# Denominators and output projections of two heads together in the next pair's steps, and q's square sums on ScalarE

## The chip, the cores and the metric

The kernel runs on all 8 cores of one Trainium2 chip. Each core has half of the rows of one of four sequences. No core writes to another; a core's inputs are its sequence (its own half of the rows first) and all weights. The metric is the device time of one launch in microseconds, on the slowest core.

## What is computed

An attention block with many query heads and one key/value head, followed by a gated feed-forward block, both with a residual and a normalization behind:

```python
# x: (4, 1024, 256), 16 heads of 128, one k and one v for all heads
xn = layernorm(x) * g_norm
q = l2norm((xn @ Wq) * 16) * sqrt(16)        # per head
k = l2norm(k) * sqrt(16)                     # k, v = split(xn @ Wkv)
attn = softmax(q @ k.T)
out = layernorm(concat_heads(attn @ v) @ Wout) * g_out
x = layernorm(x + out)
h = silu(x @ Wg * s_gate) * (x @ Wu * s_up)  # int8 weights
x = layernorm(x + h @ Wd * s_down)
```

All of it is float32. A core has 512 query rows and 1024 keys.

## The kernel before, in words

**Precision.** Matrix products are made in three passes: each factor is held as a rounded part "hi" and the rest "lo", and hi·lo, lo·hi and hi·hi are added up (`PASSES`). So every matrix that goes into a product is first copied to hi (ScalarE, "evac" or "split") and then subtracted to lo (VectorE).

**Units.** A head's scores are 1024 keys by 512 queries, worked in 4 *units* of two key tiles each (128x1024 numbers). A unit n goes through: `scores(n)` on TensorE (6 matmuls of 512 columns into `ps_s`, two buffers), `exps(n)` on ScalarE (two activations of 128x1024: p in float32 and p_hi), `p_split(n)` on VectorE (p_lo), `second(n)` on TensorE (6 matmuls, p times v, into `ps_out`). VectorE also adds the p of a head's four units (`sum_first_units`, `sum_unit`) and folds the sum (`sum_fold`), GpSimd splits it to hi and lo (`p_sum_split`), and one matmul with a matrix of ones (`denominators`) gives the softmax denominators.

**Pairs and steps.** Heads go in 8 pairs. A pair has 8 steps (`STEPS`), one unit each. The loop over pairs k = 0 to 5 is written out for every engine on its own with the same tables of steps (`AT_...`), and the last pairs are written out by hand (SPLIT = 3 heads are cut in two halves of the queries). In step s TensorE does `scores(8k + s + 2)` and `second(8k + s)`; ScalarE and VectorE do `exps` and `p_split` of unit 8k + s + 2 (`AHEAD` = 2). Each engine takes its instructions strictly in the written order, and waits on semaphores counted up by the others.

**Work between the units of pair k**, which is what the change touches:

- q of pair k+1. In step 0 TensorE runs `q_project(k + 1)`, 24 matmuls of 256 columns into `ps_aux`. ScalarE's `q_evac` squares it (`q_sq`, 128x1024) and copies it (`q32`). VectorE's `q_norm_sum` adds up the squares per row and head (128x1024 to 128x8), GpSimd's `q_rsqrt` makes the reciprocal root, ScalarE's `q_scale` scales q (four activations of 128x128 per head, in steps 1 and 2), VectorE's `q_turn` and DMAs transpose it, and it is split into `qT`.
- The output of head e (item e). ScalarE and VectorE split the product p times v (`out_split`). `denominators(e)` writes 64 columns of `ps_aux`; `den_inverse(e)` on VectorE masks, sums and inverts them (three small instructions). `project(e)`, 12 matmuls of 256 columns, writes all of `ps_aux`, and `y_add(e)` on VectorE (four instructions of 128x256) adds it, divided by the denominators, to `acc_y`.

`ps_aux` is one buffer of 1024 columns for all of these. So they take turns: q_project, its evacuation, denominators, their masking, project, y_add, and so on. TensorE waits for `y_added` before it writes over a projection. Before the change, pair k did item 2k-1 in steps 1 (denominators) and 2 (project, y_add), and item 2k in steps 4 and 6.

In what follows Q is q_project, S and V with a step's number are scores and second of that step, and a pair's times are counted from the start of its Q. The trace names L1074 (Q), L1100 (S), L1124 (V), L1133 (denominators), L1144 (project); on VectorE L658 (q_norm_sum), L686 (p_split), L721 to L727 (den_inverse), L738 (y_add); on ScalarE L467 and L472 (q_evac), L502 and L503 (exps), L479 (q_scale).

## Time and profile before

| | us |
|---|---|
| median of 3 runs (293.25 to 294.49) | 294.26 |
| the profiled execution, its own time | 292.82 |
| its span, slowest core (5) | 291.0 |
| spans of the 8 cores | 290.0 to 291.0 |

The profile's page for the slowest core:

| engine | busy us | share of the span |
|---|---|---|
| TensorE matmuls | 272.3 | 94% |
| VectorE | 271.1 | 93% |
| ScalarE | 201.6 | 69% |
| GpSimd | 48.1 | 17% |

Half of the chain that ended last lies on VectorE, a fifth on TensorE. The granted TensorE clock is at the upper level in nearly the whole run (0.999 on the mean of this core). The starts of the loop's pairs, read from the first matmul of each Q, are 27.19, 54.72, 84.12, 113.52, 142.91 and 172.33 us, and the hand-written end begins with the Q at 201.74.

To read it: the "x" of a row is how many instructions it stands for, and the square brackets at its end give the idle time in front of it and what ended that. An instruction's duration is longer than the distance to the next one's start where the two overlap, so distances between starts are what adds up.

### The profile page before, as it was taken

Reading aid. Unit: us, or ns where it says so; the run is one execution under the profiler, and the core shown is the slowest. Engines: PE = TensorE matmul, PEld = TensorE weight load, DVE = VectorE, ACT = ScalarE, POOL = GpSimd, SP = SyncE. Lnnn points to the kernel's source line nnn. Section 1 sums busy time; section 2 is a strip of 40 time slices with the busy share of each in tenths; the row PEclk is TensorE's granted clock in tenths of the full one; section 3 lists DMA queues with packets and bytes.
Section 4 is the critical chain, followed back from the end, with each engine's and each line's share of the span. In section 5 each row is a group of like instructions: output and inputs, shape, how many; then the busy total and the mean of one; then the engine's idle time right before and its main releaser. Section 6 shows DMA issues by size and latency. Waiting matters only on the chain.

```text
span 291.0 us, 4538 instructions; the slowest of 8 cores (290.0 to 291.0 us)
## 1 busy us (share of the span) xinstructions
PE 272.3 (94%) x1600; PEld 237.3 (82%) x1600; DVE 271.1 (93%) x448; ACT 201.6 (69%) x299; POOL 48.1 (17%) x97
## 2 busy tenths in 40 slices
PE   6799999999989998999899989998999999899991
PEld 4678888788878887888788878887899999799891
DVE  5898999989998999899989998999899999999794
ACT  1486998498869887988788858885748653525560
POOL 3372210120012001200120012001203100402022
PEclk9999999999999999999999999999999999999999
DMA  6671211011102110211021101110000000000011
GB/s 144 152 158 55 72 39 36 12 63 36 36 2 70 39 36 2 75 36 36 2 72 36 39 1 36 36 39 0 0 2 0 2 1 2 0 0 2 0 39 36
DMA packets 16935, 10.53 MB, mean 36 GB/s; under 512 B 4624, under 2 KB 16400, under 8 KB 16912
## 3 DMA queue, kind: packets, MB, share of 16 engines
q1 hardware_dynamic: 16640, 10.24, 13.6%
q8 instruction: 13, 0.21, 0.3%
q14 instruction: 10, 0.08, 0.1%
q10 hardware_dynamic: 272, 0.00, 0.1%
HBM read 6.56 MB, written 0.52 MB: 24 GB/s over the span
## 4 chain that ended last, share of the span: by engine, by line
DVE 50%; PE 20%; issue 17%; ACT 8%; DMA 2%; POOL 1%; DVEq 0%; SPq 0%; POOLq 0%
DVE p_lo L686 11%; DVE sum_a L697 10%; DVE acc_y L738 7%; PE ps_aux L1074 6%; PE ps_s L1218 3%; DVE q_turns L664 3%; DVE sum_a L692 3%; ACT p L502 2%; DMA wq_raw<-in_L_attn_Wq_dram 2%; ACT p_hi L503 2%; PE ps_out L1124 2%; PE ps_s L1100 2%; DVE oT_lo L731 2%; DVE sum_b L887 2%; DVE wq_lo L712 1%
## 5 line engine op out<-in xcount | busy, mean ns | idle before, releaser
L502 ACT ACTIVATE p<-ps_s 128x1024 f32<-128x1024 f32 x60 | 61.8, 1030 | 29.8 <-PE ps_s L1100 29.7
L686 DVE TENSOR_TENSOR p_lo<-p,p_hi 128x1024 fp32r<-128x1024 f32 x60 | 72.6, 1211 | 4.6 <-ACT p_hi L503 4.6
L503 ACT ACTIVATE p_hi<-ps_s 128x1024 fp32r<-128x1024 f32 x60 | 61.7, 1029 | 0.0
L1100 PE MATMUL ps_s<-qT_lo,kT_hi 128*128 128x512 f32 (+1 forms) x152 | 54.6, 359 | 0.2 <-DVE qT_lo L680 0.2
L1100 PE MATMUL ps_s<-qT_hi,kT_lo 128*128 128x512 f32 (+1 forms) x152 | 54.3, 357 | 0.0
L1100 PE MATMUL ps_s<-qT_hi,kT_hi 128*128 128x512 f32 (+1 forms) x152 | 54.2, 357 | 0.0
L1124 PE MATMUL ps_out<-p_hi,v_lo 128*128 128x512 f32 (+1 forms) x136 | 51.4, 378 | 0.0
L1124 PE MATMUL ps_out<-p_lo,v_hi 128*128 128x512 f32 (+1 forms) x136 | 50.1, 368 | 0.0
L1124 PE MATMUL ps_out<-p_hi,v_hi 128*128 128x512 f32 (+1 forms) x136 | 49.9, 367 | 0.0
L1100 PEld LDWEIGHTS ps_s<-qT_lo,kT_hi 128*128 128x128 f32 x152 | 28.6, 188 | 5.1 <-DVE qT_lo L680 0.6
L386 POOL CAST p_sum_hl<-p_sum 128x32 fp32r<-128x32 f32 x19 | 9.0, 475 | 143.3 <-DVE p_sum L703 143.3
L1100 PEld LDWEIGHTS ps_s<-qT_hi,kT_hi 128*128 128x128 f32 x152 | 28.6, 188 | 4.4
L1100 PEld LDWEIGHTS ps_s<-qT_hi,kT_lo 128*128 128x128 f32 x152 | 28.7, 189 | 4.2
L697 DVE TENSOR_TENSOR sum_a<-sum_a,p 128x1024 f32<-128x1024 f32 x26 | 31.3, 1204 | 0.0
L1124 PEld LDWEIGHTS ps_out<-p_lo,v_hi 128*128 128x128 f32 x136 | 25.6, 188 | 4.5
L1124 PEld LDWEIGHTS ps_out<-p_hi,v_lo 128*128 128x128 f32 x136 | 25.6, 188 | 3.7
L1124 PEld LDWEIGHTS ps_out<-p_hi,v_hi 128*128 128x128 f32 x136 | 25.7, 189 | 3.5
L738 DVE SCALAR_TENSOR_TENSOR acc_y<-ps_aux,rden,acc_y 128x256 f32<-128x256 f32 x58 | 23.9, 470 | 0.0
L1074 PE MATMUL ps_aux<-wq_lo,xnT_hi 128*128 128x256 f32 x56 | 16.5, 295 | 5.9 <-DVE acc_y L738 5.2
L1074 PEld LDWEIGHTS ps_aux<-wq_lo,xnT_hi 128*128 128x128 f32 x56 | 10.7, 190 | 8.6 <-DVE acc_y L738 7.3
L1144 PE MATMUL ps_aux<-wo_lo,oT_hi 128*128 128x256 f32 x62 | 17.6, 284 | 0.0
L1144 PE MATMUL ps_aux<-wo_hi,oT_hi 128*128 128x256 f32 x62 | 17.4, 281 | 0.0
(175 smaller groups left out, 576.1 us busy)
## 6 DMA issues: line engine op xcount, KB each, us to landing
qT<-q_turns SPq DMA_DIRECT2D x48, 64.0 KB, 2.1
wq_raw<-in_L_attn_Wq_dram SPq DMA_DIRECT2D x8, 256.0 KB, 3.9
wo_raw<-in_L_attn_Wout_dram SPq DMA_DIRECT2D x8, 256.0 KB, 3.1
x_own<-in_L_attn_x_dram SPq DMA_DIRECT2D x2, 256.0 KB, 3.8
x_other<-in_L_attn_x_dram SPq DMA_DIRECT2D x2, 256.0 KB, 5.1
out_dram<-y SPq DMA_DIRECT2D x4, 128.0 KB, 1.8
...
```

The source lines that it names most:

```text
L386: nc.gpsimd.tensor_copy(p_sum_hl[e % 2][:, 0, :], p_sum[e % 2][:, :]).then_inc(p_sum_hi, 1)
L502: act.activation(p32[n % NB][:, :], ps_s[n % 2][:, :], ACT.Exp, scale=SCALE)
L503: act.activation(p_hi[n % NB][:, :], ps_s[n % 2][:, :], ACT.Exp, scale=SCALE).then_inc(p_done, 1)
L664: nc.vector.transpose(turned(hd), q_blocks(hd)).then_inc(q_turned, 1)
L686: nc.vector.tensor_tensor(p_lo[n % NB][:, :], p32[n % NB][:, :], p_hi[n % NB][:, :], ALU.subtract).then_inc(p_lo_done, 1)
L692: nc.vector.tensor_tensor(sum_a[:, :], p32[0][:, :], p32[1][:, :], ALU.add).then_inc(a_done, 1)
L697: nc.vector.tensor_tensor(sum_a[:, :], sum_a[:, :], p32[j][:, :], ALU.add).then_inc(a_done, 1)
L738: return nc.vector.scalar_tensor_tensor(out=acc_y[:, t, :], in0=ps, scalar=r, in1=acc_y[:, t, :], op0=ALU.mult, op1=ALU.add)
L1074: ins = pe.matmul(ps[:, t * 2 * DH:(t + 1) * 2 * DH], xnT[a][:, c, t * P:(t + 1) * P], wq[k % 2][w][:, c, :], start=(c == 0 and m == 0), s ...
L1100: ins = pe.matmul(ps_s[n % 2][:, j * (W // per):(j + 1) * (W // per)], kT[a][:, (j0 + j) * P:(j0 + j + 1) * P], qT[k % 2][w][:, hd, q], st ...
L1124: ins = pe.matmul(ps_out[:, q], v[a][:, t, :], (p_hi, p_lo)[w][n % NB][:, j * (W // per):(j + 1) * (W // per)], start=(t == 0 and m == 0), ...
L1144: ins = pe.matmul(y_ps(e)[:, i * D:(i + 1) * D], oT[e % 2][a][:, t * P:(t + 1) * P], wo[k % 2][w][:, hd, :], start=(m == 0), stop=(m == 2))
```

## The change

Two edits, both in the loop over the pairs.

**Items in pairs.** The denominators of both heads of pair k-1 come from one matmul of 128 columns in step 1 of pair k (`pair_denominators`), with one set of three VectorE instructions of double width (`pair_inverses`). The projections of these two heads follow in steps 2 and 3, and their y_add in VectorE's steps 2 and 4. Pair 0 has none of this. Pair 5 (`LAST_PAIR`) does three items: its own first head still goes through denominators in step 5 and project and y_add in step 6.

**Square sums on ScalarE.** For k of 1 and more `q_evac` has only the copy; `q_square_sums` then makes four squaring activations of 128x128 per head, each of which also writes out its sum over the row (`accum_out`). Head 0's four stand ahead of the step's `exps`, head 1's four behind. VectorE's `q_norm_sum` is gone from there. `q_rsqrt` works per head (128x4 twice, where it was 128x8 once). In the hand-written end all eight stand ahead of the `exps`, and VectorE's `q_norm` is two instructions.

```diff
-    AT_Q, AT_DEN_ODD, AT_Y_ODD, AT_DEN_EVEN, AT_Y_EVEN = 0, 1, 2, 4, 6
+    AT_Q, AT_DEN, AT_Y, AT_Y_ADD, AT_LAST_DEN, AT_LAST_Y = 0, 1, (2, 3), (2, 4), 5, 6
...
-        p_sum_hl = [sb(f"p_sum_hl{i}", [P, 2, B], F32R) for i in range(2)]
-        den_own = sb("den_own", [P, 2 * B], F32)
+        p_sum_hl = sb("p_sum_hl", [P, 2, 2, B], F32R)
+        den_own = sb("den_own", [P, 4 * B], F32)
...
             def q_rsqrt(k, hd=1):
                 pool.wait_ge(q_sum, q_step(k, hd))
-                n = NT if k else HT
-                nc.gpsimd.tensor_tensor(q_sums(sumsq_eps, k, hd), q_sums(sumsq, k, hd), q_eps[:, 0:n], ALU.add).then_inc(q_eps_added, 1)
+                if k >= 2:
+                    pool.wait_ge(q_scaled, 2 * (k - 2) + hd + 1)
+                nc.gpsimd.tensor_tensor(q_sums(sumsq_eps, k, hd), q_sums(sumsq, k, hd), q_eps[:, 0:HT], ALU.add).then_inc(q_eps_added, 1)
...
             for k in range(PAIRS - 1):
-                q_rsqrt(k + 1)
+                for hd in range(2):
+                    q_rsqrt(k + 1, hd)
...
-                for hd in range(1 if k else 2):
+                for hd in range(0 if k else 2):
                     act.activation(q_units(q_sq, k, hd), q_units(ps, k, hd), ACT.Square).then_inc(q_squared, 1)
...
+            def q_square_sums(k, hd):
+                act.wait_ge(q_copied, k + 1)
+                for t in range(HT):
+                    u = 2 * t + hd
+                    ins = act.activation(q_sq[:, u * DH:(u + 1) * DH], q32[:, u * DH:(u + 1) * DH], ACT.Square, accum_out=sumsq[:, u:u + 1])
+                ins.then_inc(q_sum, 1)
...
                     if s == AT_Q:
                         q_evac(k + 1, ps_aux)
+                        q_square_sums(k + 1, 0)
...
                     exps(n)
+                    if s == AT_Q:
+                        q_square_sums(k + 1, 1)
...
             q_evac(k + 1, ps_aux)
+            for hd in range(2):
+                q_square_sums(k + 1, hd)
             exps(n + 2)
...
+            def pair_inverses(k):
+
+                dve.wait_ge(den_mm, 2 * k + 2)
+                nc.vector.tensor_tensor(den_own[:, :].rearrange("p (b a) -> p b a", a=QUADS), den_ps(2 * k, 2).rearrange("p (b a) -> p b a", a=QUADS),
+                                        quad_of[:, :].unsqueeze(1).broadcast_to((P, 4 * B // QUADS, QUADS)), ALU.mult).then_inc(den_masked, 2)
+                dve.wait_ge(den_masked, 2 * k + 2)
+                nc.vector.tensor_reduce(den[:, :, :], den_own[:, :].rearrange("p (h x t a) -> p h t x a", h=2, t=HT, a=QUADS),
+                                        AX.XY, ALU.add).then_inc(den_sum, 2)
+                dve.wait_ge(den_sum, 2 * k + 2)
+                nc.vector.reciprocal(rden[:, :, :], den[:, :, :]).then_inc(den_inv, 2)
...
-                        q_norm_sum(k + 1)
-                    if s == 1 and k >= 1:
-                        den_inverse(2 * k - 1)
-                    if s == 2 and k >= 1:
-                        y_add(2 * k - 1)
+                    if s == AT_DEN and k >= 1:
+                        pair_inverses(k - 1)
+                    if s in AT_Y_ADD and k >= 1:
+                        y_add(2 * (k - 1) + AT_Y_ADD.index(s))
...
-                    if s == AT_Y_EVEN:
+                    if s == AT_LAST_Y and k == LAST_PAIR:
                         y_add(2 * k)
...
-                    if s == AT_DEN_EVEN:
+                    if s == AT_LAST_DEN and k == LAST_PAIR:
                         den_inverse(2 * k)
...
-            q_norm_sum(k + 1)
             p_split(n + 2)
-            q_norm(k + 1)
+            for hd in range(2):
+                q_norm(k + 1, hd)
...
+            def pair_denominators(k):
+
+                pe.wait_ge(p_sum_lo, 2 * k + 2)
+                pe.wait_ge(same_row_made, 1)
+                pe.matmul(den_ps(2 * k, 2), same_row[:, :, :].rearrange("p a r -> p (a r)"), p_sum_hl[:, :, :, :].rearrange("p h s b -> p (h s b)"),
+                          start=True, stop=True).then_inc(den_mm, 2)
...
                     if s == AT_Q:
                         if k >= 1:
-                            pe.wait_ge(y_added, 2 * k - 1)
+                            pe.wait_ge(y_added, 2 * k - 2)
...
-                    if s == AT_DEN_ODD and k >= 1:
+                    if s == AT_DEN and k >= 1:
                         pe.wait_ge(q_copied, k + 2)
-                        denominators(2 * k - 1)
-                    if s == AT_Y_ODD and k >= 1:
-                        project(2 * k - 1)
-                    if s == AT_DEN_EVEN:
-                        if k >= 1:
-                            pe.wait_ge(y_added, 2 * k)
-                        else:
-                            pe.wait_ge(q_copied, k + 2)
+                        pair_denominators(k - 1)
+                    if s in AT_Y and k >= 1:
+                        e = 2 * (k - 1) + AT_Y.index(s)
+                        pe.wait_ge(y_added, e)
+                        project(e)
+                    if s == AT_LAST_DEN and k == LAST_PAIR:
+                        pe.wait_ge(y_added, 2 * k)
                         denominators(2 * k)
-                    if s == AT_Y_EVEN:
-                        pe.wait_ge(den_masked, 2 * k + 1)
+                    if s == AT_LAST_Y and k == LAST_PAIR:
                         project(2 * k)
                     second(n)
```

**Where it stands in the order, TensorE.** Steps 2 to 4 of a pair, the first instruction of each block with the semaphores that it waits for. Before: scores, project of item 2k-1, second, then scores, second, scores, and the denominators of item 2k.

```order
L1100 MATMUL ps_s<-qT_lo,kT_hi 128x512 [waits p_done,qt_lo]
...
L1144 MATMUL ps_aux<-wo_lo,oT_hi 128x256 [waits den_masked,wo_lo,ot_lo]
...
L1124 MATMUL ps_out<-p_hi,v_lo 128x512 [waits p_lo_done]
...
L1100 MATMUL ps_s<-qT_lo,kT_hi 128x512 [waits p_done]
...
L1133 MATMUL ps_aux<-p_sum_hl,same_row 128x64 [waits p_sum_lo,y_added]
```

After, from step 1 on: one matmul for both heads' denominators, then a projection in step 2 and another in step 3, each with `y_added` among its waits.

```order
L1160 MATMUL ps_aux<-p_sum_hl,same_row 128x128 [waits p_sum_lo,same_row_made,q_copied]
...
L1122 MATMUL ps_s<-qT_lo,kT_hi 128x512 [waits p_done,qt_lo]
...
L1171 MATMUL ps_aux<-wo_lo,oT_hi 128x256 [waits wo_lo,den_masked,ot_lo,y_added]
...
L1146 MATMUL ps_out<-p_hi,v_lo 128x512 [waits p_lo_done]
...
L1122 MATMUL ps_s<-qT_lo,kT_hi 128x512 [waits p_done]
...
L1171 MATMUL ps_aux<-wo_lo,oT_hi 128x256 [waits wo_lo,den_masked,ot_lo,y_added]
```

The second projection stands directly behind S3, and the `y_added` that it waits for is raised by the y_add of the first one.

**VectorE, steps 0 to 2 of a pair.** Before, from the split of the last output on:

```order
L731 TENSOR_TENSOR oT_lo<-ps_out,oT_hi 128x512 [waits ot_hi]
L658 TENSOR_REDUCE sumsq<-q_sq 128x8 [waits q_rnorm,q_squared]
L686 TENSOR_TENSOR p_lo<-p_2,p_hi 128x1024 [waits pv_mm,p_done]
L697 TENSOR_TENSOR sum_a<-sum_a,p_2 128x1024 [waits a_done]
L721 TENSOR_TENSOR den_own<-ps_aux,quad_of 128x64 [waits den_mm]
L724 TENSOR_REDUCE den<-den_own 128x4 [waits den_masked]
L727 RECIPROCAL rden<-den 128x4 [waits den_sum]
L686 TENSOR_TENSOR p_lo<-p_3,p_hi 128x1024 [waits pv_mm,p_done]
L664 STREAM_TRANSPOSE q_turns<-q 128x512 [waits qt_moved0,q_scaled]
L697 TENSOR_TENSOR sum_a<-sum_a,p_3 128x1024 [waits a_done]
L703 TENSOR_REDUCE p_sum<-sum_a 128x32 [waits p_sum_lo,a_done]
L738 SCALAR_TENSOR_TENSOR acc_y<-ps_aux,rden,acc_y 128x256 [waits y_added,den_inv,y_mm]
```

After:

```order
L754 TENSOR_TENSOR oT_lo<-ps_out,oT_hi 128x512 [waits ot_hi]
L698 TENSOR_TENSOR p_lo<-p_2,p_hi 128x1024 [waits pv_mm,p_done]
L709 TENSOR_TENSOR sum_a<-sum_a,p_2 128x1024 [waits a_done]
L733 TENSOR_TENSOR den_own<-ps_aux,quad_of 128x128 [waits den_mm]
L736 TENSOR_REDUCE den<-den_own 128x8 [waits den_masked]
L739 RECIPROCAL rden<-den 128x8 [waits den_sum]
L698 TENSOR_TENSOR p_lo<-p_3,p_hi 128x1024 [waits pv_mm,p_done]
L677 STREAM_TRANSPOSE q_turns<-q 128x512 [waits qt_moved0,q_scaled]
L709 TENSOR_TENSOR sum_a<-sum_a,p_3 128x1024 [waits a_done]
L715 TENSOR_REDUCE p_sum<-sum_a 128x32 [waits p_sum_lo,a_done]
L761 SCALAR_TENSOR_TENSOR acc_y<-ps_aux,rden,acc_y 128x256 [waits y_added,den_inv,y_mm]
```

The reduction is gone and the three small instructions are wider; between `p_split` of step 0 and the y_add the order is the same, but the item that this y_add closes is now 2k-2 and not 2k-1.

**ScalarE, steps 0 and 1.** Before:

```order
L467 ACTIVATE q_sq<-ps_aux 128x1024 [waits q_turned,q_mm]
L472 ACTIVATE q<-ps_aux 128x1024
L502 ACTIVATE p_2<-ps_s 128x1024 [waits a_done,pv_mm,s_mm]
L503 ACTIVATE p_hi<-ps_s 128x1024
L502 ACTIVATE p_3<-ps_s 128x1024 [waits a_done,pv_mm,s_mm]
```

After:

```order
L475 ACTIVATE q<-ps_aux 128x1024 [waits q_turned,q_mm]
L481 ACTIVATE q_sq,sumsq<-q 128x128 [waits q_copied]
L481 ACTIVATE q_sq,sumsq<-q 128x128 x3
L512 ACTIVATE p_2<-ps_s 128x1024 [waits a_done,pv_mm,s_mm]
L513 ACTIVATE p_hi<-ps_s 128x1024
L481 ACTIVATE q_sq,sumsq<-q 128x128 [waits q_copied]
L481 ACTIVATE q_sq,sumsq<-q 128x128 x3
L512 ACTIVATE p_3<-ps_s 128x1024 [waits a_done,pv_mm,s_mm]
```

One large activation became eight small ones, four on each side of the exps of step 0.

## Rows read from the trace of the kernel before

**Rows 1.** Busy time by engine in the stretch of pair 3 (columns first).

```profile
core 5: us, PE busy (x) PEld busy (x) DVE busy (x) ACT busy (x) POOL busy (x), PEclk, DMA share, GB/s
113.52:142.91 29.39, 28.36 (x146) 23.89 (x146) 28.49 (x40) 24.38 (x35) 3.14 (x6) 1.00 0.14 37
```

**Rows 2.** Timeline of TensorE in pair 3: start, duration, instruction, idle before it.

```profile
113.52 0.39 PE L1074 MATMUL ps_aux<-wq_lo,xnT_hi 128*128 128x256 f32 x1 [1.04 <-DVE acc_y L738]
...
120.67 0.48 PE L1124 MATMUL ps_out<-p_hi,v_lo 128*128 128x512 f32 x1
...
123.53 0.28 PE L1144 MATMUL ps_aux<-wo_lo,oT_hi 128*128 128x256 f32 x1
...
124.95 0.39 PE L1124 MATMUL ps_out<-p_hi,v_lo 128*128 128x512 f32 x1
...
126.34 0.39 PE L1100 MATMUL ps_s<-qT_lo,kT_hi 128*128 128x512 f32 x1
...
127.73 0.39 PE L1124 MATMUL ps_out<-p_hi,v_lo 128*128 128x512 f32 x1
...
140.34 0.39 PE L1124 MATMUL ps_out<-p_hi,v_lo 128*128 128x512 f32 x1
...
142.91 0.39 PE L1074 MATMUL ps_aux<-wq_lo,xnT_hi 128*128 128x256 f32 x1 [1.04 <-DVE acc_y L738]
```

**Rows 3.** Timeline of VectorE in pair 3, steps 0 to 2 and the pair's end.

```profile
118.59 1.21 DVE L658 TENSOR_REDUCE sumsq<-q_sq 128x8 f32<-128x1024 f32 x1
120.49 1.23 DVE L686 TENSOR_TENSOR p_lo<-p,p_hi 128x1024 fp32r<-128x1024 f32 x1 [0.69 <-ACT p_hi L503]
...
122.77 0.22 DVE L721 TENSOR_TENSOR den_own<-ps_aux,quad_of 128x64 f32<-128x64 f32 x1
...
123.37 1.21 DVE L686 TENSOR_TENSOR p_lo<-p,p_hi 128x1024 fp32r<-128x1024 f32 x1
124.50 0.70 DVE L664 STREAM_TRANSPOSE q_turns<-q 128x512 f32<-128x512 f32 x1
...
127.51 1.62 DVE L738 SCALAR_TENSOR_TENSOR acc_y<-ps_aux,rden,acc_y 128x256 f32<-128x256 f32 x4
...
141.21 1.65 DVE L738 SCALAR_TENSOR_TENSOR acc_y<-ps_aux,rden,acc_y 128x256 f32<-128x256 f32 x4
```

**Rows 4.** Timeline of ScalarE in pair 3, steps 0 and 1.

```profile
116.69 1.03 ACT L467 ACTIVATE q_sq<-ps_aux 128x1024 f32<-128x1024 f32 x1 [1.66 <-PE ps_aux L1074]
117.61 1.02 ACT L472 ACTIVATE q<-ps_aux 128x1024 f32<-128x1024 f32 x1
118.51 1.03 ACT L502 ACTIVATE p<-ps_s 128x1024 f32<-128x1024 f32 x1
...
122.67 1.27 ACT L479 ACTIVATE q<-q,rnorm 128x128 f32<-128x128 f32 x4
```

**Rows 5.** Groups of small ScalarE instructions: count, busy us, mean ns, idle before.

```profile
L583 ACT ACTIVATE h_hi<-h 128x256 fp32r<-128x256 f32 x15 | 6.2, 413 | 4.2 <-DVE h L961 4.2
...
L573 ACT ACTIVATE silu_out<-half_neg 128x1 f32<-128x1 f32 x1 | 0.2, 203 | 0.0
```

**Rows 6.** Timelines of TensorE and VectorE in pair 0.

```profile
52.48 0.39 PE L1124 MATMUL ps_out<-p_hi,v_lo 128*128 128x512 f32 x1
...
54.72 0.38 PE L1074 MATMUL ps_aux<-wq_lo,xnT_hi 128*128 128x256 f32 x1 [0.70 <-DVE acc_y L737]
...
36.73 1.22 DVE L686 TENSOR_TENSOR p_lo<-p,p_hi 128x1024 fp32r<-128x1024 f32 x1
...
40.88 1.18 DVE L686 TENSOR_TENSOR p_lo<-p,p_hi 128x1024 fp32r<-128x1024 f32 x1
```

**Rows 7.** Timeline of VectorE where the hand-written end begins.

```profile
208.71 1.23 DVE L686 TENSOR_TENSOR p_lo<-p,p_hi 128x1024 fp32r<-128x1024 f32 x1 [0.69 <-ACT p_hi L503]
210.05 1.23 DVE L675 TENSOR_TENSOR q<-q,rnorm 128x1024 f32<-128x1024 f32 x1
211.19 0.22 DVE L721 TENSOR_TENSOR den_own<-ps_aux,quad_of 128x64 f32<-128x64 f32 x1
```

More of the change, by code:

```diff
@@ L213, in units_done, with den_ps @@
             return UH * (e + 1) if e < WHOLE else LAST + 2 * (e - WHOLE + 1)
-        def den_ps(e):
+        def den_ps(e, count=1):
             start = 0 if e < WHOLE else OWN
-            return ps_aux[:, start:start + 2 * B]
+            return ps_aux[:, start:start + count * 2 * B]
+        LAST_PAIR = PAIRS - 3
         def y_ps(e):
@@ L243, in q_step @@
         def q_step(k, hd=1):
-            return hd + 1 if k == 0 else k + 2
+            return 2 * k + hd + 1
         def q_sums(of, k, hd):
-            return of[:, :] if k else of[:, :].rearrange("p (t h) -> p h t", h=2)[:, hd]
+            return of[:, :].rearrange("p (t h) -> p h t", h=2)[:, hd]
         def by_pe(k):
@@ L270, in q_units @@
         def q_units(of, k, hd):
-            return (of[:, :].rearrange("p (n d) -> p n d", d=DH) if k else
-                    of[:, :].rearrange("p (t h d) -> p h t d", h=2, d=DH)[:, hd])
+            return of[:, :].rearrange("p (t h d) -> p h t d", h=2, d=DH)[:, hd]
         def down_out(t):
@@ L673, in q_norm @@
                 dve.wait_ge(q_copied, k + 1)
-                n = NT if k else HT
                 nc.vector.tensor_tensor(q_units(q32, k, hd), q_units(q32, k, hd),
-                                        q_sums(rnorm, k, hd).unsqueeze(2).broadcast_to((P, n, DH)), ALU.mult).then_inc(q_normed, 1)
+                                        q_sums(rnorm, k, hd).unsqueeze(2).broadcast_to((P, HT, DH)), ALU.mult).then_inc(q_normed, 1)
             def qt_split(k, hd, ps):
@@ L720, in den_inverse @@
                 ts = tiles(e)
-                nc.vector.tensor_tensor(den_own[:, :].rearrange("p (b a) -> p b a", a=QUADS), den_ps(e).rearrange("p (b a) -> p b a", a=QUADS),
+                nc.vector.tensor_tensor(den_own[:, 0:2 * B].rearrange("p (b a) -> p b a", a=QUADS), den_ps(e).rearrange("p (b a) -> p b a", a=QUADS),
                                         quad_of[:, :].unsqueeze(1).broadcast_to((P, 2 * B // QUADS, QUADS)), ALU.mult).then_inc(den_masked, 1)
                 dve.wait_ge(den_masked, e + 1)
-                nc.vector.tensor_reduce(den[:, e % 2, ts.start:ts.stop], den_own[:, :].rearrange("p (x t a) -> p t x a", t=len(ts), a=QUADS),
+                nc.vector.tensor_reduce(den[:, e % 2, ts.start:ts.stop], den_own[:, 0:2 * B].rearrange("p (x t a) -> p t x a", t=len(ts), a=QUADS),
                                         AX.XY, ALU.add).then_inc(den_sum, 1)
@@ L1078, in q_transpose @@
             def q_transpose(k, hd, ps):
-                pe.wait_ge(q_normed, hd + 1 if k == 0 else 3)
+                pe.wait_ge(q_normed, hd + 1 if k == 0 else hd + 3)
                 for t in range(HT):
@@ L1130, in denominators @@
                 pe.wait_ge(p_sum_lo, e + 1)
-                if e == 0:
-                    pe.wait_ge(same_row_made, 1)
-                pe.matmul(den_ps(e), same_row[:, :, :].rearrange("p a r -> p (a r)"), p_sum_hl[e % 2][:, :, :].rearrange("p s b -> p (s b)"),
+                pe.matmul(den_ps(e), same_row[:, :, :].rearrange("p a r -> p (a r)"), p_sum_hl[:, e % 2, :, :].rearrange("p s b -> p (s b)"),
                           start=True, stop=True).then_inc(den_mm, 1)
+            def pair_denominators(k):
[3 more added lines that the diff above has]
+                          start=True, stop=True).then_inc(den_mm, 2)
             def project(e):
```

10 lines of the change are left out of this document (4 added, 6 removed).

## The prediction, as it was made before the change was run

> **What bounds the kernel now.** I read the busy table first: in pair 3 TensorE has 28.36 us of matmuls in 29.39, VectorE 28.49, ScalarE 24.38 [rows 1]. With two engines that full, shares don't tell who waits for whom, so the timelines decide. TensorE has one wait in a pair: Q starts only when VectorE's y_add of item 2k is done [rows 2]. V7 starts at 140.34 and takes 1.39 (as 124.95 to 126.34), so TensorE is ready at 141.73 and begins at 142.91: 1.18 us lost, 28.21 of work. VectorE too has one wait, 0.69 us in front of the p_split of step 0, which ScalarE's exps hold up [rows 3]. So the period is a loop: Q, its evacuation on ScalarE, exps, p_split at 6.97 us behind the start of Q (120.49 - 113.52), then 22.4 us of VectorE without a gap to the end of y_add at 142.86, then Q. The same 29.4 stands between the starts of pairs 1 to 5 and the end; pair 0 has 27.53.
>
> **VectorE's relief.** Gone per pair: the reduction (1.21, but it lies ahead of the 0.69 wait and is thus not in the loop), one set of den_inverse (122.77 to 123.37 = 0.60), and y_add of item 2k moves from the end of the pair to its middle. Wider denominators cost 0.07 more in each of two instructions (1024 against 512 columns cost about 0.53 us more on VectorE: 1.21 to 0.68, so 64 cost 0.07), 0.14 in all. VectorE then needs some 27.1 us of work in a pair. It is no longer the bound.
>
> **TensorE's floor.** One denominators matmul less saves 0.12 (0.03, and the V behind it takes 1.48 where others take 1.39), its double width costs 0.03 at most: 28.1 us. If nothing else waited, a pair would take 28.1 and gain 1.3.
>
> **The new wait.** The second projection stands behind S3, just where V3 stood: everything ahead of it is as before (Q, S0, V0, S1, denominators, V1, S2, one projection, V2, S3). So TensorE wants it at 127.73 - 113.52 = 14.21. It must wait for y_add of item 2k-2, which stands in VectorE's order where the old one did, at 127.51 to 129.13, 13.99 to 15.61 behind the start of Q [rows 2, 3]. That was harmless: the old reader of this y_add was the denominators matmul 2.8 us later. Now it holds TensorE, and behind the waiting matmul are V3, S4 and all that follows; nobody can fill the gap, since TensorE keeps its order. And this y_add is tied to Q by the loop above, so VectorE's relief doesn't move it: VectorE only idles longer in front of the p_split of step 0, which ScalarE gates.
>
> **The price of the squares, c from start to start.** The trace before has no activation that writes a sum. From below: 128x256 from SBUF takes 413 ns [rows 5], 128 fewer columns cost 0.11 less (128x1024 takes 0.41 more than 128x512, so 0.08 to 0.11), and neighbours overlap by about 0.12 (1.03 against 0.91 between the starts of q_sq and the copy [rows 4]): 0.19 us, with the sum for nothing. The four scaled copies of the same size take 1.27 together, with the next instruction 1.17 behind their start: 0.29 each [rows 4]. If writing the sum out is an operation of its own, the nearest row is the 128x1 activation, 203 ns [rows 5], less the overlap 0.08, or in full: c = 0.28 or 0.39. I take 0.29, and 0.19 and 0.39 as the ends.
> The Trainium skill, "ScalarE: Activation LUTs", section "What ACT_TABLE_LOAD costs", gives an activation with immediate operands 186 ns plus 0.833 ns per column and an overlap of 93 ns, thus 0.20 us here, and the sum below would be about +2.2 us by it. Its 93 ns more for a pointer operand agree with the scaled copies, 0.29 by the trace.
>
> **ScalarE in step 0.** Before, q_sq starts at 3.17 and exps at 4.99. After: the copy 1.02, 0.04 for handing its result to the squares (VectorE's rows show that gap between dependent instructions), 4c, so exps starts 4c - 0.76 later: 0.40 for c = 0.29. p_split and all behind it move by that. The other four squares stand ahead of the exps of step 1, which begins at 6.04 + 8c = 8.36, so p_hi is ready at 10.31; VectorE comes to the p_split of step 1 at 6.97 + 0.40 + 2.88 + 0.14 = 10.39. Just met. The q_turn behind it needs q_scale, ready at 8.36 + 1.83 + 1.27 = 11.46, wanted at 11.52: just met. GpSimd's two chains have over 2 us of room. For c above 0.3 both become waits, and each ns of c then counts eight times.
>
> **The sum.**
> - Pairs 1 to 4: y_add ends at 15.61 + 0.40 + 0.14 = 16.15, the projection starts 0.05 later (as Q does now), 1.99 late. Period 28.11 + 1.99 = 30.10 against 29.39: +0.71 each, +2.84.
> - Pair 0: project and denominators leave (1.42, as 123.53 to 124.95 [rows 2], and 0.12), and the wait for y_add (54.72 - 52.48 - 1.39 = 0.85) [rows 6]: -2.39. But the squares put the p_split of step 1 from 36.73 to 37.81, that of step 2 from 40.88 to 41.96, and V4 (wanted at 42.59) must wait for its end, 43.14, and the handover: +0.60. Together -1.79.
> - Pair 5: its own floor grows by the third projection and denominators, 1.54; the same 1.99; and project of item 10 waits 0.66 for the masking, because its denominators stand only one V and one S ahead and VectorE has a p_split in front that waits for exps. 28.11 + 1.54 + 1.99 + 0.66 = 32.30 against 29.41: +2.89.
> - The end: all eight squares stand ahead of exps, so p_split moves from 208.71 by 8c - 0.76 = 1.56, and the q_norm behind it had a wait of 0.19 (208.71 + 1.15 to 210.05) that takes up as much, while its two halves cost 0.06 more than the whole: +1.43 [rows 7]. VectorE has next to no gap from there to 260 us, so it stays.
>
> -1.79 + 2.84 + 2.89 + 1.43 = +5.4 us. On the span of 291.0 that is 296.4; with the 1.82 outside the span 298.2 for an execution like the profiled one, and the median of the runs lies 1.44 above that one: **299.6 us**. With c = 0.19: -2.39 + 4 x 0.31 + 2.48 + 0.63 = +2.0, 296.2. With c = 0.39: -0.98 + 4 x 1.48 + 3.65 + 2.23 = +10.8, 305.1.
>
> **Rival 1, faster: the relief counts and the wait doesn't come.** VectorE is the fullest engine and ScalarE has 5 us to spare in a pair [rows 1]. If y_add of item 2k-2 ended by 14.16, TensorE would run at its floor: -1.28 x 4, -2.39, +0.2 in pair 5 and +0.6 at the end, -6.7, **287.6 us**. It decides at 2.0 us less than the 16.15 above. Against it: 1.45 of these are already in the trace before, whatever the squares cost. 9%.
> The Trainium skill, "Perfetto Trace Analysis", section "Optimizing Scalar/DVE Operations", speaks for this rival: where VectorE is saturated, moving work to ScalarE may make sense; the same section speaks against small activations, as each pays its overhead again. The trace agrees that VectorE is saturated, but shows the removed reduction in front of a wait.
>
> **Rival 2, no change.** The gain of pair 0 and of the wait at Q balances the new one if this is 1.2 us and not 2.0, that is, if y_add ends at 15.4, before even the cheapest squares allow it; it would take exps earlier than my handover and c. 293 to 295.7: 9%.
>
> **Rival 3, dear squares.** If writing out a sum costs more than a whole small activation (c = 0.5), the q_turn waits for q_scale, the stall is 3.6 us, and the sum about +17: 311 us. 7%.
>
> **How the numbers follow.** The forecast's mechanism with c from 0.19 to 0.39 (296.2 to 305.1) has 75%. The range of 294.5 to 305.5 takes in a part of rival 2 and leaves out rivals 1 and 3, some 20%. A measurement of this kernel tells 0.5% (1.5 us) from no change; all of the forecast's cases lie beyond it: slower 0.82, same 0.09, faster 0.09.
>
> **What would show it.** Right: no wait at Q in pairs 1 to 4 (and the end), but one of about 2 us in front of the second projection, released by y_add's line; starts of Q 30.1 apart; VectorE idle for about 2.8 us ahead of the p_split of step 0; pair 0 shorter by 1.8; squares 0.29 apart. Wrong: a projection that starts right behind S3, or Q still waiting; squares at 0.2 or 0.4 move the size, not the sign. If the first projection or V3 waited instead, ScalarE would have become the bound.

## The result, and the profile after

The changed kernel takes 305.77 us (median of 4 runs, 304.18 to 307.16), the kernel before 293.91 in runs beside it: a ratio of 1.039, with an interval of 1.034 to 1.045. It is slower, as forecast, but by 11.9 us where 5.4 were forecast, and 0.3 us beyond the upper end of the range. The profiled execution took 306.12 us.

The head of the profile of after, for its slowest core, which is core 5 again: span, busy times, the granted clock in 40 slices, the chain that ended last by engine, and the costliest group.

```profile
span 304.3 us, 4651 instructions; the slowest of 8 cores (300.0 to 304.3 us)
PE 279.3 (92%) x1595; PEld 240.9 (79%) x1595; DVE 263.0 (86%) x427; ACT 211.9 (70%) x404; POOL 62.5 (21%) x111
PEclk9999999997999799999999999899999999999997
PE 32%; DVE 29%; ACT 18%; issue 15%; DMA 2%; POOL 2%; SPq 1%; DVEq 0%; POOLq 0%; ACTq 0%
L698 DVE TENSOR_TENSOR p_lo<-p,p_hi 128x1024 fp32r<-128x1024 f32 x60 | 72.8, 1215 | 25.3 <-ACT p_hi L513 25.1
```

VectorE has 8 us less to do than before and TensorE five matmuls less, yet TensorE is busy for 7 us more. Three slices inside the run show a dip of the granted clock (7, 7 and 8 in the third line). So two things have to be read: where TensorE waits, and what happens to its clock.

**The wait.** Timeline of TensorE in pair 3, as [rows 2] of before; the last line is the start of the next pair.

```profile
118.30 0.28 PE L1096 MATMUL ps_aux<-wq_lo,xnT_hi 128*128 128x256 f32 x1
...
132.37 0.40 PE L1122 MATMUL ps_s<-qT_hi,kT_hi 128*128 128x512 f32 x1
134.60 0.38 PE L1171 MATMUL ps_aux<-wo_lo,oT_hi 128*128 128x256 f32 x1 [1.83 <-DVE acc_y L761]
134.82 0.28 PE L1171 MATMUL ps_aux<-wo_hi,oT_lo 128*128 128x256 f32 x1
...
148.58 0.28 PE L1096 MATMUL ps_aux<-wq_lo,xnT_hi 128*128 128x256 f32 x1
```

Q no longer waits. The only wait of the pair stands in front of the second projection, released by y_add: 134.60 less 132.37 is 2.23, of which one matmul's distance is 0.23, so 2.0 us are lost. The bracket gives 1.83 for the same wait, since it counts the idle time from the modelled end of the matmul ahead. Where waits of several kernels are compared below, it is by this bracket figure, called idle time; what is lost is some 0.17 more. The pair takes 30.28.

**VectorE** in the same pair, as [rows 3]:

```profile
125.61 1.23 DVE L698 TENSOR_TENSOR p_lo<-p,p_hi 128x1024 fp32r<-128x1024 f32 x1 [2.55 <-ACT p_hi L513]
...
127.89 0.28 DVE L733 TENSOR_TENSOR den_own<-ps_aux,quad_of 128x128 f32<-128x128 f32 x1
128.28 0.29 DVE L736 TENSOR_REDUCE den<-den_own 128x8 f32<-128x128 f32 x1
128.67 0.20 DVE L739 RECIPROCAL rden<-den 128x8 f32<-128x8 f32 x1
128.79 1.21 DVE L698 TENSOR_TENSOR p_lo<-p,p_hi 128x1024 fp32r<-128x1024 f32 x1
...
132.93 1.62 DVE L761 SCALAR_TENSOR_TENSOR acc_y<-ps_aux,rden,acc_y 128x256 f32<-128x256 f32 x4
```

The time of the reduction is now idle time in front of the p_split of step 0 (2.55, where 0.69 stood in [rows 3]). This p_split still waits for ScalarE's exps, and they come 0.34 later: it starts 7.31 behind the start of Q (125.61 - 118.30), where it was 6.97. The three inverses take 0.90 from start to start (128.79 - 127.89), 0.30 more than before.

**ScalarE** in the same pair, as [rows 4]: the copy and the first two squares.

```profile
121.39 1.06 ACT L475 ACTIVATE q<-ps_aux 128x1024 f32<-128x1024 f32 x1
122.48 0.31 ACT L481 ACTIVATE q_sq<-q 128x128 f32<-128x128 f32 x1
122.69 0.19 ACT L481 ACTIVATION_READ_ACCUMULATOR q_sq<-q 128x1 f32 x1
122.79 0.30 ACT L481 ACTIVATE q_sq<-q 128x128 f32<-128x128 f32 x1
...
123.67 1.00 ACT L512 ACTIVATE p<-ps_s 128x1024 f32<-128x1024 f32 x1
```

Each square is followed by an instruction of its own that writes the sum out. The four take 1.19 (122.48 to 123.67), 0.30 each: c is as forecast.

**The clock.** Pair 2 of the same core takes 31.79, 1.5 more than pair 3, in the same order of work and with the same wait. Its timeline from the wait on:

```profile
102.80 0.39 PE L1171 MATMUL ps_aux<-wo_lo,oT_hi 128*128 128x256 f32 x1 [1.83 <-DVE acc_y L761]
103.02 0.28 PE L1171 MATMUL ps_aux<-wo_hi,oT_lo 128*128 128x256 f32 x1
103.14 0.32 PE L1171 MATMUL ps_aux<-wo_hi,oT_hi 128*128 128x256 f32 x1
103.25 0.41 PE L1171 MATMUL ps_aux<-wo_lo,oT_hi 128*128 128x256 f32 x1
103.46 0.42 PE L1171 MATMUL ps_aux<-wo_hi,oT_lo 128*128 128x256 f32 x1
...
103.89 0.41 PE L1171 MATMUL ps_aux<-wo_lo,oT_hi 128*128 128x256 f32 x1
104.10 0.41 PE L1171 MATMUL ps_aux<-wo_hi,oT_lo 128*128 128x256 f32 x1
...
105.17 0.63 PE L1146 MATMUL ps_out<-p_hi,v_lo 128*128 128x512 f32 x1
```

The second and third matmul stand 0.12 and 0.11 in front of the next one; from 103.25 on, half a microsecond after the wait, matmuls of 256 columns stand 0.21 apart. The granted clock in the 2.4 us behind the wait, pair 2 and then pair 3:

```profile
core 5: us, PE busy (x) PEld busy (x) DVE busy (x) ACT busy (x) POOL busy (x), PEclk, DMA share, GB/s
102.80:105.20 2.40, 2.40 (x13) 2.40 (x14) 2.40 (x3) 0.14 (x1) 0.00 (x0) 0.59 0.00 0
134.60:137.00 2.40, 2.40 (x16) 2.24 (x17) 2.40 (x3) 0.14 (x1) 0.00 (x0) 1.00 0.00 0
```

0.59 on the mean means that most of the stretch ran at the lower level (1.2 GHz), against all of it at the upper (2.4 GHz) in pair 3. In pair 5 of this core the clock is down from the first matmul behind the wait on, which lasts 0.58 in place of 0.39:

```profile
195.44 0.58 PE L1171 MATMUL ps_aux<-wo_lo,oT_hi 128*128 128x256 f32 x1 [2.23 <-DVE acc_y L761]
```

A fall costs some 1.55 us. The lengths of pairs 1 to 5 fall into two groups with nothing between: 30.3 or 31.8 to 31.9, and for pair 5, which has one item more, 33.0 or 34.4 to 34.6. Of the 40 such pairs of the 8 cores 17 are of the long kind, one to three on each core. Core 0 has one and the shortest span (300.0); core 5 has three and the longest (304.3). Core 1 has three as well and 302.3: it came to its pair 0 1.4 us earlier and was through it 0.6 us faster.

**The account on core 5**, whose span grew by 13.3 us:

| | measured | forecast |
|---|---|---|
| ahead of pair 0 | +0.2 | 0 |
| pair 0 | -0.2 | -1.8 |
| pairs 1 to 4 | +2.4, +2.4, +0.9, +0.9 | +0.7 each |
| pair 5 | +5.1 | +2.9 |
| end | +1.7 | +1.4 |

Three falls of the clock make 4.7 of the 7.9 us that were missing on this core, pair 0 another 1.6. The rest is in small amounts: 0.13 to 0.17 in each of pairs 1 to 4 (the second projection starts at 16.30 instead of 16.20 behind the start of Q, and what follows takes 13.97 instead of 13.90), 0.7 in pair 5, 0.2 ahead of pair 0 and 0.3 at the end. Over the 8 cores pair 0 is 0.2 to 0.8 shorter than before, at the median 0.6.

### The profile page after: what moved, and what is told of

It is laid out like the page before. It is cut to its first block, busy times and chain, and to the rows that moved or that the text cites. A ratio compares the mean times of both kernels' runs of the same rounds, so it can differ in the third digit from the quotient of the medians.

```text
span 304.3 us, 4651 instructions; the slowest of 8 cores (300.0 to 304.3 us)
## 1 busy us (share of the span) xinstructions
PE 279.3 (92%) x1595; PEld 240.9 (79%) x1595; DVE 263.0 (86%) x427; ACT 211.9 (70%) x404; POOL 62.5 (21%) x111
## 4 chain that ended last, share of the span: by engine, by line
PE 32%; DVE 29%; ACT 18%; issue 15%; DMA 2%; POOL 2%; SPq 1%; DVEq 0%; POOLq 0%; ACTq 0%
PE ps_out L1146 9%; PE ps_s L1122 7%; DVE sum_a L709 5%; ACT p_hi L513 4%; PE ps_aux L1171 4%; DVE acc_y L761 4%; ACT p L512 4%; DVE p_lo L698 4%; ACT q_sq L481 3%; PE ps_s L1243 3%; PE ps_aux L1096 3%; ACT q L475 2%; DVE sum_b L909 2%; DVE q_turns L677 1%; DMA x_own<-in_L_attn_x_dram 1%
## 5 line engine op out<-in xcount | busy, mean ns | idle before, releaser
L698 DVE TENSOR_TENSOR p_lo<-p,p_hi 128x1024 fp32r<-128x1024 f32 x60 | 72.8, 1215 | 25.3 <-ACT p_hi L513 25.1
L1146 PE MATMUL ps_out<-p_lo,v_hi 128*128 128x512 f32 (+1 forms) x136 | 50.8, 374 | 0.0
L1146 PE MATMUL ps_out<-p_hi,v_hi 128*128 128x512 f32 (+1 forms) x136 | 50.7, 373 | 0.0
L709 DVE TENSOR_TENSOR sum_a<-sum_a,p 128x1024 f32<-128x1024 f32 x26 | 31.4, 1209 | 0.0
L1171 PE MATMUL ps_aux<-wo_lo,oT_hi 128*128 128x256 f32 x62 | 19.6, 316 | 11.2 <-DVE acc_y L761 7.7
L519 ACT ACTIVATE oT_hi<-ps_out 128x512 fp32r<-128x512 f32 (+1 forms) x19 | 10.2, 537 | 24.2 <-PE ps_out L1146 20.5
L1171 PEld LDWEIGHTS ps_aux<-wo_lo,oT_hi 128*128 128x128 f32 x62 | 12.5, 202 | 15.5 <-DVE acc_y L761 9.5
L375 POOL TENSOR_TENSOR sumsq_eps<-sumsq,q_eps 128x4 f32<-128x4 f32 x16 | 9.3, 583 | 49.1 <-ACT q_sq L481 48.3
```

The source lines that it names most:

```text
L375: nc.gpsimd.tensor_tensor(q_sums(sumsq_eps, k, hd), q_sums(sumsq, k, hd), q_eps[:, 0:HT], ALU.add).then_inc(q_eps_added, 1)
L519: act.activation(oT[e % 2][0][:, columns(e)], ps_out[:, bank(e)], ACT.Copy).then_inc(ot_hi, 1)
L698: nc.vector.tensor_tensor(p_lo[n % NB][:, :], p32[n % NB][:, :], p_hi[n % NB][:, :], ALU.subtract).then_inc(p_lo_done, 1)
L709: nc.vector.tensor_tensor(sum_a[:, :], sum_a[:, :], p32[j][:, :], ALU.add).then_inc(a_done, 1)
L1146: ins = pe.matmul(ps_out[:, q], v[a][:, t, :], (p_hi, p_lo)[w][n % NB][:, j * (W // per):(j + 1) * (W // per)], start=(t == 0 and m == 0), ...
L1171: ins = pe.matmul(y_ps(e)[:, i * D:(i + 1) * D], oT[e % 2][a][:, t * P:(t + 1) * P], wo[k % 2][w][:, hd, :], start=(m == 0), stop=(m == 2))
```

## The experiments

Two theories of the missing part stood against each other. One: the wait is dearer than its length, because TensorE's clock falls behind it. The other: the falls come from elsewhere (the chip's load, the squares), and the wait costs 2.0 us.

### The two edits, each alone

`pairs_only` keeps the pair-wise denominators and projections and gives the squares back to VectorE.

```diff
-                        q_square_sums(k + 1, 0)
...
-                    if s == AT_Q:
-                        q_square_sums(k + 1, 1)
...
                             out_split(2 * k - 1)
+                        q_norm_sum(k + 1)
```

> The items in pairs as in the changed kernel, but q's squares as before (one large activation and the reduction on VectorE). Theory (the wait at the second projection is set by the loop from Q over exps and VectorE's order): exps of step 0 starts at 4.99 us behind Q again, so the wait at the second projection is 1.6 us instead of 2.0, starts of Q 29.9 apart where the clock stays up, pair 0 25.4 us long, pair 5 32.6, the end as before: span +3 us over the kernel before without any fall of the clock, and 1.55 us more for each pair in which the clock falls, so 297 to 302 us. Rival (the squares on ScalarE are the main cost): about as fast as before, 293 to 295, and no wait of more than 0.5 us at the second projection.

`squares_only` is the kernel before with the squares on ScalarE.

```diff
                         q_evac(k + 1, ps_aux)
+                        q_square_sums(k + 1, 0)
...
                     exps(n)
+                    if s == AT_Q:
+                        q_square_sums(k + 1, 1)
...
-                        q_norm_sum(k + 1)
```

> The kernel before with q's square sums on ScalarE as in the changed kernel, the items one by one as before. Theory (the reduction lay in front of a wait, so that its going frees nothing, while eight small activations hold up exps by 0.40 us): starts of Q 29.8 apart (29.4 before), pair 0 1.1 us longer, the end 1.4 us longer: +4.5 us, 298.5 us; more if the longer wait at Q (1.6 us) lets the clock fall. Rival (VectorE's busy time sets the period): 1.2 us less in each pair, 286 to 288 us.

Measured: 296.51 us for `pairs_only`, ratio 1.008 (1.005 to 1.011), just below the expected 297 to 302, and 299.31 for `squares_only`, ratio 1.019 (1.012 to 1.025), where 298.5 was expected. TensorE's wait in each, core 3 of `pairs_only` and then core 1 of `squares_only`, and VectorE's p_split of step 0 on that core:

```profile
129.13 0.39 PE L1169 MATMUL ps_aux<-wo_lo,oT_hi 128*128 128x256 f32 x1 [1.67 <-DVE acc_y L758]
```

```profile
115.86 0.39 PE L1083 MATMUL ps_aux<-wq_lo,xnT_hi 128*128 128x256 f32 x1 [1.21 <-DVE acc_y L748]
```

```profile
93.27 1.23 DVE L696 TENSOR_TENSOR p_lo<-p,p_hi 128x1024 fp32r<-128x1024 f32 x1 [2.22 <-ACT p_hi L511]
```

Moving the items alone already makes the new wait at the second projection; a pair takes 29.9. With the old order and new squares the old wait at Q stays and a pair takes 29.95: the reduction that left VectorE became idle time, 2.22 us of it (last line), and shortened nothing. In neither did the clock fall behind a wait in any of 40 pairs. Taken alone the edits cost 0.8 and 1.9%, 2.7% together, and the change as a whole 3.9%. The 1.2% between are 3.7 us, of the size of the falls; by the intervals of the three ratios this difference is uncertain by some 0.9%, so the traces carry the argument and not this sum. Of these three kernels only the one with both edits shows falls, and only in it does the idle time at the second projection reach 1.83; in `pairs_only` it is 1.61 to 1.67.

### The same wait with TensorE at work

`filler` is the changed kernel with eight matmuls of 512 columns and zero weights in front of the second projection's wait. They add zero to the running sum in `ps_out`. They fill the place where TensorE would idle, and nothing else waits for them. The zeros are set once, ahead of the loop.

```diff
                         e = 2 * (k - 1) + AT_Y.index(s)
+                        if s == AT_Y[1]:
+                            for _ in range(8):
+                                pe.matmul(ps_out[:, bank(2 * k)], zeros[:, :], kT[0][:, 0:OWN], start=False, stop=False)
                         pe.wait_ge(y_added, e)
```

> The changed kernel with eight matmuls of 512 columns with zeros as weights, added into the running sum, ahead of TensorE's wait in front of the second projection (they take 1.86 us; the result doesn't change). Theory (the granted clock falls because TensorE stands idle for 2 us): a wait of about 0.1 to 0.2 us is left, no pair shows a lower granted clock, each pair 1 to 4 takes 30.3 us on every core, and the slowest core loses 3 to 5 us less than the changed kernel: 301 to 302.5 us. Rival (the slow stretches come from something else in steps 3 and 4, such as y_add and the projection in one buffer): the same 30.3 or 31.8 us pairs as in the changed kernel, and 305 to 306 us.

Measured: 301.10 us, ratio 1.023 (1.019 to 1.027): work was added, and 4.7 us are gone. The added matmuls on core 7 (timeline), and the stretch behind them (windows):

```profile
159.57 2.03 PE L1222 MATMUL ps_out<-kT_hi,zeros 128*128 128x512 f32 x8
```

```profile
161.59:163.99 2.40, 2.40 (x18) 2.23 (x17) 2.40 (x3) 0.12 (x1) 0.00 (x0) 1.00 0.00 0
```

Pairs 1 to 4 take 30.27 to 30.34 on all cores and pair 5 takes 33.0; the long kind is gone, 0 of 40. The order, the squares and the moment at which the second projection starts are those of the changed kernel; what differs is that TensorE was not idle. The theory that the falls come from elsewhere is out. The spans, 297.5 to 299.2, are also what the forecast would have been for a wait that costs its length and a pair 0 as measured: 5.4 + 1.6 on 291.0 is 298.0.

### A longer wait without the squares

`pairs_delay` is `pairs_only` with one unused VectorE addition in front of each pair's first y_add, which makes the wait longer by a third of a microsecond.

```diff
+                    if s == AT_Y_ADD[0] and k >= 1:
+                        nc.vector.tensor_tensor(sum_b[:, 0:D], x_own[:, 0, :], x_own[:, 1, :], ALU.add)
                     if s in AT_Y_ADD and k >= 1:
```

> The kernel with the items in pairs and the squares as before, and one more VectorE addition of 128x256 (0.33 us from start to start, its result is not used) ahead of the first y_add of each pair, so that the wait at the second projection is 2.0 us as in the changed kernel, without any squares on ScalarE. Theory (the wait's length decides on the clock): the longer wait alone costs 5 x 0.33 = 1.7 us, and the granted clock falls again behind some of the waits (in the changed kernel 1 to 3 of 5 on a core, 1.55 us each), so the slowest core takes 3 to 5 us more on top: 300.5 to 303 us. Rival (the clock falls because of the squares on ScalarE or their timing): no fall, 298.2 us.

Measured: 301.13 us, ratio 1.023 (1.020 to 1.027), 4.6 above `pairs_only`. The expectation calls the wait equal to the changed kernel's, but its 2.0 us there is what is lost. By idle time `pairs_delay` has 1.94 to 2.00 at the second projection, 0.1 to 0.2 more than pairs 1 to 4 of the changed kernel (1.83 to 1.88). On core 1 the wait and the stretch behind it:

```profile
101.49 0.39 PE L1171 MATMUL ps_aux<-wo_lo,oT_hi 128*128 128x256 f32 x1 [1.99 <-DVE acc_y L758]
```

```profile
101.49:103.89 2.40, 2.40 (x12) 2.40 (x13) 2.40 (x3) 0.00 (x0) 0.00 (x0) 0.57 0.01 3
```

A normal pair takes 30.21, 0.3 more than in `pairs_only`. 13 of 40 pairs take some 1.55 more than that, with a lower clock behind the wait (0.57 in the row above). So the squares are not needed for the falls; a third of a microsecond more of wait was enough. Five pairs of 0.33 make 1.7 of the 4.6 us; the rest is two falls or so on the slowest core.

With every wait of over 1.6 us in the loops of all these kernels put in order of its idle time:

| idle time | where | falls |
|---|---|---|
| 1.61 to 1.69 | `pairs_only`, and pair 5 of the three kernels of the next sections | 0 of 64 |
| 1.83 to 1.88 | pairs 1 to 4 of the changed kernel | 14 of 32 |
| 1.94 to 2.00 | `pairs_delay` | 13 of 40 |
| 2.18 to 2.23 | pair 5 of the changed kernel | 3 of 8 |

None of the 64 waits of up to 1.69 us was followed by a fall, and 30 of the 80 from 1.83 us up were; among these a longer wait did not make falls more frequent.

### The wait taken away

`yadd_early` is the changed kernel with the first y_add moved from VectorE's step 2 to its step 1, ahead of the addition and the fold.

```diff
-                    if s in AT_Y_ADD and k >= 1:
-                        y_add(2 * (k - 1) + AT_Y_ADD.index(s))
+                    if s == AT_Y_ADD[1] and k >= 1:
+                        y_add(2 * k - 1)
...
                         q_turn(k + 1, AT_TURN.index(s))
+                    if s == 1 and k >= 1:
+                        y_add(2 * k - 2)
```

> The changed kernel with the first y_add of each pair moved on VectorE from step 2 to step 1, ahead of sum_unit and sum_fold (2.4 us earlier). Theory: the wait at the second projection is gone and with it the low clock, but Q then waits for wq_lo, which VectorE reaches only 29.4 us behind the last Q: pairs 1 to 4 29.4 us each, pair 5 about 31.4, pair 0 27.3, the end as in the changed kernel: 296 to 298.5 us. Rival (TensorE's floor decides as soon as the wait is gone): pairs of 28.3 us and 291 to 293 us.

Measured: 298.92 us, ratio 1.016 (1.011 to 1.021), 0.4 above the expected range, as pair 5 takes 32.7 and not 31.4. The wait at the second projection is gone, and no pair shows a fall of the clock. Pairs 1 to 4 take 29.57, since another wait took its place, as TensorE's timeline shows on core 2:

```profile
143.96 0.35 PE L1098 MATMUL ps_aux<-wq_lo,xnT_hi 128*128 128x256 f32 x1 [0.67 <-DVE wq_lo L724]
```

Q waits for the split of its own weights (`wq_split`), which VectorE makes in step 5, last of all behind the sum and the fold. That is the wait which pair 0 of the changed kernel has too (0.73, shown below), and which y_add had hidden before. `yadd_wq_early` moves the split ahead of the last sum of step 5 as well.

```diff
                     if s == UH + 1:
+                        wq_split(k + 2)
                         sum_unit(2 * k + 1, 3)
...
                         sum_fold(2 * k + 1)
-                        if k + 2 < PAIRS:
-                            wq_split(k + 2)
```

> The changed kernel with the first y_add in VectorE's step 1 and wq_split ahead of the last sum_unit and sum_fold of step 5 (2.9 us earlier). Theory: neither the second projection nor Q waits any more; what is left in pairs 1 to 4 is the 0.3 us wait of scores for qT_lo, so 28.6 us each, pair 5 30 to 31, pair 0 26.1, the end 1.6 us longer than before the change: 292 to 294.5 us. Rival (VectorE's order is full, and moving an instruction ahead only makes the next one late): pairs of 29.4 us, 297 to 299 us.

Measured: 295.05 us, ratio 1.003 (1.001 to 1.005). A pair takes 28.70, and pair 0 26.0 at the median of the cores, 0.8 us less than in `yadd_early`, where its weights are split late: the larger part of pair 0's miss. The expectation was a little low because of pair 5, 32.6 where 30 to 31 were expected. TensorE in pair 5 (core 2):

```profile
192.99 0.30 PE L1154 MATMUL ps_aux<-p_sum_hl,same_row 128*128 128x64 f32 x1 [0.73 <-DVE acc_y L761]
...
197.82 0.36 PE L1172 MATMUL ps_aux<-wo_lo,oT_hi 128*128 128x256 f32 x1 [1.68 <-DVE den_own L744]
```

Its third item waits for the second y_add, and then for its masking, which VectorE reaches only behind two p_splits, a sum and the splits of `oT` and `qT`.

### Do the squares help once the waits are gone?

`pairs_early` has these same moves, with the squares on VectorE; that is `pairs_only` with the diffs of `yadd_early` and `yadd_wq_early`.

> The same two moves with the square sums on VectorE as before the change. Theory: exps of step 0 is 0.4 us earlier and the end as before the change; pairs 1 to 4 28.4 to 28.6 us, pair 5 30.5, pair 0 25.3: 4 to 5 us less than the kernel before, 288.5 to 291 us. Rival (VectorE needs the relief of the reduction): its load of 28.4 us a pair plus the wait for exps makes pairs of 29.4, and the time is that of the kernel before, 293 to 295 us.

Measured: 293.88 us, ratio 0.999 (0.997 to 1.002), where 288.5 to 291 was expected. From pair 2 on a pair takes 29.33, 0.6 more than with the squares on ScalarE; I had expected it to be as short. In step 1 VectorE now waits, on core 4:

```profile
152.94 0.71 DVE L673 STREAM_TRANSPOSE q_turns<-q 128x512 f32<-128x512 f32 x1 [0.82 <-ACT q L488]
```

The chain over VectorE's reduction, GpSimd's root and ScalarE's scaling ends too late for the q_turn, and the first y_add stands behind it. Here the squares on ScalarE, whose sums are there early, are worth 0.6 us per pair. That is their worth in this order of VectorE: in `best_b` below, where the y_add stands ahead of the q_turn, a pair with the reduction on VectorE takes 28.5. `pairs_early` as a whole is still 1.2 us faster than `yadd_wq_early`: pair 0 takes 25.1 against 26.0, and the end behind the loop 89.0 against 90.9, since there all eight squares stand ahead of exps. These two make up for what the pairs lose; the rest seems to lie ahead of the loop, whose start differs from core to core (25.9 to 28.3 us on 15 of these 16 cores, 30.1 on one).

### Versions that beat both

`best_a` is `yadd_wq_early` with three more moves: the second y_add in step 5 for pairs 1 to 4, pair 5's masking first in its step 5 with its second y_add still in step 4, and the hand-written end as it was before (one large square, reduction on VectorE). `best_b` has the same moves with VectorE's reductions everywhere, and the first y_add ahead of the q_turn.

```diff
-                    if s in AT_Y_ADD and k >= 1:
-                        y_add(2 * (k - 1) + AT_Y_ADD.index(s))
+                    if s == (4 if k == LAST_PAIR else 5) and k >= 1:
+                        y_add(2 * k - 1)
+                    if s == AT_LAST_DEN and k == LAST_PAIR:
+                        den_inverse(2 * k)
...
-            for hd in range(2):
-                q_square_sums(k + 1, hd)
             exps(n + 2)
```

> As yadd_wq_early (squares on ScalarE in the loop, first y_add in VectorE's step 1, wq_split early), with three more moves: the second y_add in step 5 instead of 4 in pairs 1 to 4 (so that the split of qT stands ahead of it), pair 5's masking first in step 5, and the hand-written end as in the kernel before (one large square, the reduction on VectorE). Theory (what is left are single waits, each with its own cause): pairs 1 to 4 28.4 us instead of 28.7 (no wait for qT_lo), pair 5 1.1 us shorter than its 32.6, the end 1.4 us shorter: 3.5 to 4 us less than yadd_wq_early's 295.05, 291 to 292 us, about 1% below the kernel before. Rival (VectorE's order is full): below 1 us of gain, 294 to 295 us.

> As best_a, but the square sums on VectorE everywhere, and the first y_add ahead of q_turn (which in pairs_early waited 0.82 us for q_scale, because the reduction stands in front of GpSimd's root). Theory: VectorE has 28.4 to 28.5 us of work in a pair and sets the period: pairs 1 to 4 28.6 to 28.9 us, pair 5 31.5, pair 0 25.4, the end as before: 289.5 to 291.5 us, at or just below best_a. Rival (without the relief the waits of pairs_early come back elsewhere): pairs of 29.3 us and 293 to 294 us.

Measured: 289.47 us for `best_a`, ratio 0.987 (0.983 to 0.990), and 288.93 for `best_b`, ratio 0.987 (0.983 to 0.991). Both beat the kernel before by 1.3% and can't be told from each other. Both came out below their expected ranges (291 to 292 and 289.5 to 291.5); the kernel before, run beside them, was also 1.5 us faster than beside the earlier kernels (293.02 against 294.52). One pair of each (windows; core 2 of `best_a`, core 4 of `best_b`):

```profile
109.62:137.77 28.15, 28.15 (x146) 23.72 (x145) 27.11 (x36) 25.81 (x50) 6.77 (x8) 1.00 0.14 38
```

```profile
108.52:137.00 28.48, 28.19 (x146) 23.68 (x145) 28.21 (x37) 24.41 (x35) 6.68 (x6) 1.00 0.14 38
```

In `best_a` TensorE has no gap in a pair: 28.15 of work in 28.15, near the forecast's floor of 28.11. Against the 29.40 of before that is 1.25 us per pair, for the items in pairs, the squares on ScalarE and the moves together; with the reduction on VectorE (`best_b`) it is 0.9. Pair 5 still takes 31.9, and in `best_b` 32.0 to 32.1.

## Why the prediction was right and wrong, step by step

- **What bounds the kernel**, a loop from Q over ScalarE and 22.4 us of VectorE to y_add: right. `squares_only` took VectorE's reduction away and lengthened the loop by 0.55: the p_split of step 0 comes 0.40 later, as forecast (93.27 - 85.90 = 7.37 behind the start of Q, against 6.97), and the other 0.15 lies behind it.
- **VectorE's relief** outside the loop: right (27.11 us of work in a pair of `best_a`, 27.1 forecast). The wider inverses were mis-sized, 0.30 more and not 0.14: the first two are each 0.06 to 0.07 longer, as reckoned, but the distance from one to the next grew from 0.25 to 0.39.
- **TensorE's floor**, 28.1: right (28.15 in `best_a`, 28.28 in pair 3 of after).
- **The new wait**, its place, its releaser and its 1.99 us: right in each of pairs 1 to 4 (2.00 to 2.04 lost).
- **The price of the squares** and c = 0.29: right (0.30), and it is made as the bound was built, of an activation and an operation that writes the sum. The Trainium skill, "ScalarE: Activation LUTs", section "What ACT_TABLE_LOAD costs", has a figure from which the estimate for the activation is 0.20 us. The trace agrees for the activation alone (122.79 to 122.99), and the write-out adds 0.09 to 0.10. By the estimate alone the sum would have been 3 us lower.
- **The sum, pairs 1 to 5**: here the forecast failed. The step "Period 28.11 + 1.99" prices the wait at its length. It puts what the clock does behind the wait at nothing, without a reason. The runs show in its place that behind such waits the granted clock falls to the lower level in 17 of 40 cases (13 of 40 in `pairs_delay`), that each fall costs some 1.55 us, and that none comes when TensorE is kept at work (`filler`) or idle for 1.61 to 1.67 (`pairs_only`). With three on the slowest core that is 4.7 us, the larger part of the miss. [rows 1] and the clock of before held no hint: TensorE's longest wait in a pair was 1.18 us.
- **Pair 0**: mis-sized, -0.2 instead of -1.8. These are the figures of core 5; at the median of the cores it is -0.6. The forecast took the whole wait at Q away with y_add, and Q has a second condition right behind it:

```profile
54.68 0.35 PE L1096 MATMUL ps_aux<-wq_lo,xnT_hi 128*128 128x256 f32 x1 [0.73 <-DVE wq_lo L724]
```

  This is 0.9 of the 1.6 us, and moving the split in `yadd_wq_early` gave back 0.8 at the median. The other 0.7 are inside the pair: the wait at V4 (0.52 idle) was in the forecast, the one at S6 behind exps (0.32 idle, 0.5 lost) was not, and on some cores it isn't there. In this pair ScalarE waited 1.14 for a DMA of the turned q; that this made exps late is not shown.
- **Pair 5**: the wait in front of its third projection was near (0.62 idle, 0.8 lost, where 0.66 was forecast). At its first wait 2.35 to 2.4 us are lost and not 2.0, on all cores; a gap of 0.25 in VectorE ahead of the p_split of step 1, for which the trace names no wait and which every core has, is part of it. The rest stays open.
- **The end**: +1.7 for +1.4, near.
- **The rivals**: rival 1 (the relief counts, 287.6 us) fell, since the wait did come. With the y_add and the weights' split moved, `best_a` shows its gain of 1.28 per pair (1.25), but 1.3% for the whole, about half of its 6.7 us. The Trainium skill, "Perfetto Trace Analysis", section "Optimizing Scalar/DVE Operations", says that moving work off a saturated VectorE may make sense. The runs here agree only once the order's waits are gone: the same edit cost 1.9% in `squares_only`, while a pair of `yadd_wq_early` is 0.6 us shorter than one of `pairs_early`. Rival 2 (no change) fell: the y_add ends 16.25 behind the start of Q, and it needed 15.4. Rival 3 (dear squares) fell with c.

Not settled: behind which of the equal waits the clock falls. In the changed kernel 6 of the 17 falls lie in pair 1 and 3 in pair 5, the other 8 in pairs 2 to 4, in other pairs on each core. And no wait had an idle time between 1.69 and 1.83 us.
